# Attention scores of K = 32 in four row groups at once, in place of bf16 parts that pass through DRAM

## The chip, the cores and the metric

The kernel runs on one core of one Trainium2 chip. The metric is the device time of the program in microseconds, the median of several executions. The engines are TensorE (PE, with its weight loads shown apart as PEld), VectorE (DVE), ScalarE (ACT), GpSimd (POOL) and SyncE (SP), which here only issues DMAs. Each engine runs its own instructions in order and waits on semaphores.

## What is computed

Sixteen batches `b` of 128 rows by 256 columns pass through two layers, each of a cross attention and a feed-forward part. The change touches the first attention and the first feed-forward part:

```python
# _L0_xattn_ref: 8 heads of 16 rows each; q is the layer-normed x, k = v = ctx
qh = q.reshape(b * 8, 16, 256); kh = k.reshape(b * 8, 16, 256); vh = v.reshape(b * 8, 16, 256)
qk = jnp.einsum('bdm,bdn->bmn', qh, kh) * scale          # 256 x 256 scores from a contraction of 16
sm = jax.nn.softmax(qk, axis=-1)
ret = jnp.einsum('bmn,bcn->bcm', sm, vh)
# _L0_ffn_ref: a router picks, for each of 16 experts, the 128 rows with the highest gate;
# all experts share one matrix
logits = xf @ router_w + router_b; S = softmax(logits)
G, idx = top_k(S.T, 128); out = tokens @ expert_w + expert_b; y = zeros.at[idx].add(G * out)
x = x + attention(layernorm(x), ctx, ctx); x = x + ffn(layernorm(x))
# then a second attention with a mask, and a feed-forward part over the upper half of the rows
```

A head's scores are needed twice: with `m` on the partitions, to find the maximum over `n`, and transposed, with `n` on the partitions, for the exponentials and the product with the values.

## The kernel before

All engines run programs written out by hand; what waits for what is set by semaphores with constant or counted values. There are four stages. The first (attention and the products for router and expert) is the one the change rewrites; then come the router's softmax and the search for each expert's threshold (15 digits, `find_digit`), and the second layer with its output (`turn`). The last two stages are the same code before and after.

In the first stage the unit is a pair of batches `u` (16 heads, `STEPS`). `load_stage` brings x and ctx of a pair. `stats_q`, `root_q` and `scale_q` norm x into `qn`. Since q and k are split into three bf16 parts each (`high_k`, `rest_k`, `mid_k`, `low_k`, the same for q, on ACT and POOL), a product of 16 rows becomes six products: the parts go to DRAM (`write_k_parts`, `write_q_parts`) and come back, stacked six times 16 = 96 rows deep (`load_stacks`, into `k_stack` and `q_stack`, three slots). `scores` (L1045) multiplies 96 rows with 128 columns by 256 columns in bf16, twice per head; DVE's `maximum` (L544) finds the maxima of 2 x 256 scores. `max_t` transposes the maxima of a batch, `neg_high` and `neg_low` make two bf16 parts of their negatives, and `load_neg_max` writes these by DMA into rows 96 and 97 of `q_stack`. `scores_t` (L1059) then makes the transposed scores, less their maxima, from 98 rows; ACT's `exponential` (L881) follows, and every four heads `values` (L1074) makes eight fp32 products with 32 columns of weights each, in four column groups.

On PE the scores of pair u+1 alternate head by head with the transposed scores of pair u; two banks of PSUM serve each. After the values, DVE turns the result (`turn_over`, `invert`, `normalize`, `turn_back`), POOL adds x (`add_x1`) and norms it (`stats_1`, `scale_rows`), `xn_t` transposes it and `yw` (L1103) multiplies by 272 columns: 256 of the expert's matrix, 16 of the router's. DVE takes both from PSUM (`take_yw`, L586).

Of the kernel before, what the change touches and what calls it, by code (L numbers as in the profile page):

```python
# [14 lines left out]
P = 128  # L15
NB = 16
# [5 lines left out]
STEPS = 2 * NH  # L22
# [9 lines left out]
QROWS = 6 * C  # L32
K_PARTS = (0, 1, 2, 0, 1, 0)
Q_PARTS = (0, 0, 0, 1, 1, 2)
STACK_LOADS = 16 * (len(K_PARTS) + len(Q_PARTS))
SROWS = QROWS + 2
GROUP = 4
# [5 lines left out]
def build_program(nc, x, ctx_2048, mask, router_w, router_b, expert_w, expert_b,  # L43
                  w_r, b_r, w1, b1, w2, b2, out):
    with ExitStack() as stack:
# [10 lines left out]
        q_parts_dram = nc.dram_tensor("q_parts_dram", (NU, 3, NH, C, 2 * D), BF16, kind="Internal").ap()  # L56
        k_parts_dram = nc.dram_tensor("k_parts_dram", (NU, 3, NH, C, 2 * D), BF16, kind="Internal").ap()


        xs = sb("xs", [P, NB, D])  # L60
        ctx = sb("ctx", [P, NB, D])
        ctx_stage = sb("ctx_stage", [P, 2, D])
        x_stage = sb("x_stage", [P, 2, D])
        x_new = sb("x_new", [P, 2, D])
        x_new3 = sb("x_new3", [P, 2, D])
        vt = sb("vt", [P, NB, 2, P])

        values_ones = sb("values_ones", [P, 2, 2, NH // 2, 2, Q])
        y = sb("y", [P, NB, D])
        q_stack = sb("q_stack", [P, SLOTS, NH, 2, D], BF16)  # L70
        k_stack = sb("k_stack", [P, SLOTS, NH, 2, D], BF16)
        probs_more = ctx[:, 0:8, :].rearrange("p (s b) n -> p s (b n)", s=4)
        probs = sb("probs", [P, 4, 512])
# [6 lines left out]
        q_rest = sb("q_rest", [P, 2 * D])  # L80
        q_parts = sb("q_parts", [P, 3, 2 * D], BF16)
        k_rest = sb("k_rest", [P, 2 * D])
        k_parts = sb("k_parts", [P, 3, 2 * D], BF16)
        row_max = sb("row_max", [P, 2, 2, NH])
        neg_max = sb("neg_max", [NH, 2, 2, D], BF16)
# [27 lines left out]
        work_p = sb("work_p", [P, 2], I32)  # L113
        free_f = sb("free_f", [P, P])
# [6 lines left out]
        ones_bf = sb("ones_bf", [2, 2 * D], BF16)  # L121
# [47 lines left out]
        zg = q_stack[:, 0].rearrange("p h b n -> p (h b n)").bitcast(F32).rearrange("p (k t) -> p k t", k=2)  # L169
        w1s = k_stack[:, 0].rearrange("p h b n -> p (h b n)").bitcast(F32).rearrange("p (k f) -> p k f", k=2)  # L170
        w2s = k_stack[:, 1].rearrange("p h b n -> p (h b n)").bitcast(F32).rearrange("p (k n) -> p k n", k=NF)
# [8 lines left out]
        score_bank = [bank("score_bank0"), bank("score_bank1")]  # L180
        scoret_bank = [bank("scoret_bank0"), bank("scoret_bank1")]
        pv_bank = [bank("pv_bank0"), bank("pv_bank1")]
        first_score_bank = score_bank + pv_bank
        t0_bank = bank("t0_bank")
        t1_bank = bank("t1_bank")


        c_bank, d_bank = score_bank, scoret_bank
        hid_bank, y_bank, put_bank = pv_bank, t0_bank, [t1_bank, t0_bank]
        pick_t_psum = t1_bank[:, 0:P // 2].bitcast(BF16)  # L190

        names = """passed kept w_ones x_loaded ctx_loaded staged parts_written stacks_loaded w_small w_big mask_loaded
        iota_done ident_done consts_done ones_done k_high k_rest k_mid k_split q_ready q_high q_rest q_mid q_split stats_q var_q root_q
        var1 root1 values_ready norm_step bn1
        scores_ready max_done scorest_ready exp_done pv_done max_t ctx_t vt_done neg_hi neg_done
        x1_done stats1 xn_ready xn_t xnt_copied yw_ready yw_done
# [5 lines left out]
        neg_loaded = [sem("s_neg_loaded0"), sem("s_neg_loaded1")]  # L202
# [9 lines left out]
        def head_of(j):  # L212

            return 2 * (j % GROUP) + (j % NH) // GROUP

        def probs_of(j):
            return (probs if j % 8 < GROUP else probs_more)[:, j % GROUP, :]

# [7 lines left out]
        def _(sp):  # L226
# [3 lines left out]
            def load_stage(u):  # L230
                if not is_first(u):
                    sp.wait_ge(s["ctx_t"], u)
                    sp.wait_ge(s["k_split"], u)
                    sp.wait_ge(s["q_split"], u)
                sp.dma_start(ctx_stage[:, :, :], ctx_rows[:, bass.ds(2 * u, 2), :]).then_inc(s["staged"], 16)
                sp.dma_start(x_stage[:, :, :], x_rows[:, bass.ds(2 * u, 2), :]).then_inc(s["staged"], 16)

            def load_x(u):
                sp.dma_start(xs[:, bass.ds(2 * u, 2), :], x_rows[:, bass.ds(2 * u, 2), :]).then_inc(s["x_loaded"], 16)

            def write_k_parts(u):
                sp.wait_ge(s["k_split"], u + 1)
                for part in range(3):
                    sp.dma_start(k_parts_dram[u, part].rearrange("h d n -> (h d) n"),
                                 k_parts[:, part, :]).then_inc(s["parts_written"], 16)

            def write_q_parts(u):
                sp.wait_ge(s["q_split"], u + 1)
                for part in range(3):
                    sp.dma_start(q_parts_dram[u, part].rearrange("h d n -> (h d) n"),  # L250
                                 q_parts[:, part, :]).then_inc(s["parts_written"], 16)

            def load_stacks(u, reused):
                slot = u % SLOTS
                wait_apart(sp, s["parts_written"], 96 * (u + 1))
# [1067 lines left out]
```

## Time and profile before

| | us |
|---|---|
| median of 3 executions | 424.42 (424.06 to 428.87) |
| the profiled execution | 428.23 |
| its span, first to last instruction | 426.4 |

| engine | busy us | share of the span |
|---|---|---|
| PE | 285.6 | 67% |
| PEld | 190.4 | 45% |
| DVE | 262.9 | 62% |
| ACT | 164.3 | 39% |
| POOL | 140.3 | 33% |

The profiled execution lasts 0.9% longer than the median, and 1.8 us more than its own span. Busy time of PE is that of records, which overlap; a record of a matmul runs from its start to its modelled end, so a single one is longer than the step to the next. One fp32 matmul leaves two records (and two weight loads), a bf16 matmul or a transpose leaves one. PE's clock has two levels, 1.2 and 2.4 GHz; the granted clock is shown as 0.5 and 1.0. At the start of the span the view shows 1.0 throughout, but the records up to the first value group have the lengths of the low level (1.94 us for a group that takes 1.07 us later).

### The profile page before, as it was taken

To read this page: it belongs to the slowest core of one execution; us is meant where nothing else is said; L and a number is where in the kernel's file an instruction comes from. 1 tells how busy PE (TensorE), PEld (TensorE's weight loads), DVE (VectorE), ACT (ScalarE), POOL (GpSimd) and SP (SyncE) were. 2 spreads that over 40 slices of the span, in tenths; PEclk is the share of its full clock that TensorE was granted. 3 is DMA by queue.
4 is the path that set the end of the run, shared out by engine and by line. 5 is a ranking of instruction groups with operands and counts; after the bars stand their busy time and mean duration, and the time that the engine had idled before them with its cause. 6 is when DMAs were issued, how large, how long until landed. Compare 5 with 4: busy or idle time off the path is not lost. (4 is left out here: it accounts for less than half of the span.)

```text
span 426.4 us, 7527 instructions
## 1 busy us (share of the span) xinstructions
PE 285.6 (67%) x1872; PEld 190.4 (45%) x1872; DVE 262.9 (62%) x882; ACT 164.3 (39%) x395; POOL 140.3 (33%) x266
## 2 busy tenths in 40 slices
PE   1143875846957957758589772100459999999996
PEld 0011433523624524425336331000337988888884
DVE  5856384464744744855548443888467888877631
ACT  3100552535424524426235440322112565445621
POOL 1103426555374473565213532000133323333200
PEclk9999996698876965988959896555555999999999
DMA  2899496491871943924900019000000000000001
GB/s 90 197 219 115 135 204 111 126 136 39 168 94 64 172 60 103 165 66 85 127 2 2 3 36 357 0 1 0 0 2 0 1 27 25 25 0 25 25 27 49
DMA packets 35882, 32.87 MB, mean 77 GB/s; under 512 B 4834, under 2 KB 35474, under 8 KB 35858
## 3 DMA queue, kind: packets, MB, share of 16 engines
q1 hardware_dynamic: 35346, 32.47, 37.1%
q10 hardware_dynamic: 512, 0.13, 0.2%
q8 instruction: 9, 0.15, 0.1%
q14 instruction: 15, 0.12, 0.1%
HBM read 24.02 MB, written 8.39 MB: 76 GB/s over the span
## 5 line engine op out<-in xcount | busy, mean ns | idle before, releaser
L544 DVE TENSOR_REDUCE row_max<-score_bank 128x2 f32<-128x512 f32 x112 | 75.3, 679 | 83.8 <-PE score_bank L1045 83.6
L1059 PE MATMUL scoret_bank<-q_stack,k_stack 98*128 98x256 bf16 (+1 forms) x256 | 59.9, 326 | 55.4 <-DMA q_stack<-neg_max 34.5
L1045 PE MATMUL score_bank<-k_stack,q_stack 96*128 (+1 forms) x240 | 56.3, 326 | 12.0 <-DMA q_stack<-q_parts_dram 9.7
L1059 PEld LDWEIGHTS scoret_bank<-q_stack,k_stack 98*128 98x128 bf16 (+1 forms) x256 | 26.3, 111 | 74.7 <-issue 52.2
L881 ACT ACTIVATE probs<-scoret_bank 128x512 f32<-128x512 f32 x64 | 35.9, 585 | 44.1 <-PE scoret_bank L1059 43.9
L881 ACT ACTIVATE ctx<-scoret_bank 128x512 f32<-128x512 f32 x64 | 36.5, 598 | 28.4 <-PE scoret_bank L1059 17.2
L359 POOL TENSOR_SCALAR var_eps<-mv 128x1 f32<-128x1 f32 x48 | 9.1, 190 | 103.7 <-DVE mv L749 70.5
L1045 PEld LDWEIGHTS score_bank<-k_stack,q_stack 96*128 (+1 forms) x240 | 23.5, 110 | 39.1 <-issue 14.5
L1201 PE MATMUL pv_bank<-q_stack,k_stack 128*128 (+1 forms) x256 | 36.1, 285 | 0.4 <-ACT q_stack L1021 0.4
L1201 PEld LDWEIGHTS pv_bank<-q_stack,k_stack 128*128 128x128 f32 x256 | 33.8, 201 | 1.3 <-issue 0.9
L361 POOL TENSOR_TENSOR rstd<-var_eps,minus_half 128x1 f32<-128x1 f32 x48 | 26.5, 552 | 8.8 <-POOL var_eps L359 8.8
L1283 PE MATMUL t_bank<-k_stack,probs 128*128 128x256 f32 x128 | 29.4, 382 | 0.0
L1283 PEld LDWEIGHTS t_bank<-k_stack,probs 128*128 128x128 f32 x128 | 23.7, 190 | 2.9
L381 POOL TENSOR_TENSOR x_new<-attended,xs 128x256 f32<-128x256 f32 x16 | 11.6, 728 | 39.0 <-DVE attended L574 39.0
L1074 PE MATMUL pv_bank<-ctx,values_ones 128*32 128x256 f32 x256 | 22.3, 478 | 1.0 <-ACT ctx L881 1.0
L1103 PE MATMUL t_bank<-wr_moving,xnt 128*128 128x272 f32 x64 | 22.1, 476 | 0.9 <-ACT xnt L922 0.9
L1074 PE MATMUL pv_bank<-probs,values_ones 128*32 128x256 f32 x256 | 22.1, 474 | 0.0
L1015 ACT ACTIVATE probs<-pv_bank,b1s 128x128 f32<-128x128 f32 x64 | 17.6, 379 | 11.8 <-PE pv_bank L1201 11.7
L887 ACT ACTIVATE neg_max<-t_bank 8x256 bf16<-8x256 f32 x16 | 6.0, 372 | 39.8 <-PE t_bank L1083 39.8
L996 ACT COPY xnt<-score_bank 128x256 f32<-128x256 f32 x16 | 6.0, 372 | 39.0 <-PE score_bank L1222 39.0
L388 POOL TENSOR_SCALAR xn<-x_new,mv,rstd 128x256 f32<-128x256 f32 x16 | 19.6, 1224 | 3.2 <-issue 2.8
L1090 PE MATMUL t_bank<-ident,ctx_stage 128*128 128x128 f32 x32 | 8.5, 422 | 15.7 <-DMA x_stage<-in_x_dram 15.7
(188 smaller groups left out, 548.2 us busy)
## 6 DMA issues: line engine op xcount, KB each, us to landing
k_stack<-k_parts_dram SPq DMA_DIRECT2D x48, 128.0 KB, 4.4
q_stack<-q_parts_dram SPq DMA_DIRECT2D x48, 128.0 KB, 7.0
k_parts_dram<-k_parts SPq DMA_DIRECT2D x24, 128.0 KB, 1.8
q_parts_dram<-q_parts SPq DMA_DIRECT2D x24, 128.0 KB, 1.8
ctx_stage<-in_ctx_dram SPq DMA_DIRECT2D x8, 256.0 KB, 2.7
x_stage<-in_x_dram SPq DMA_DIRECT2D x8, 256.0 KB, 3.3
xs<-in_x_dram SPq DMA_DIRECT2D x8, 256.0 KB, 7.7
ctx<-in_ctx_dram SPq DMA_DIRECT2D x1, 2048.0 KB, 8.2
```

Source lines behind the costliest of these rows:

```text
L361: pool.tensor_tensor(dst, work, minus_half[:, 0:dst.shape[1]], ALU.pow).then_inc(s[ready], 1)
L381: pool.tensor_tensor(x_new[:, i, :], attended[:, i, :], xs[:, b, :], ALU.add).then_inc(s["x1_done"], 1)
L388: pool.tensor_scalar(xn[:, i, :], x_new[:, i, :], mv[:, i, 0:1], rstd[:, i:i + 1], ALU.subtract, ALU.mult).then_inc(s["xn_ready"], 1)
L544: dve.tensor_reduce(row_max[:, i, :, head_of(h)], score_bank[h % 2][:, :].rearrange("p (m n) -> p m n", m=2), AX.X, ALU.max).then_inc(s["m ...
L881: act.activation(probs_of(j), scoret_bank[j % 2][:, :], ACT.Exp).then_inc(s["exp_done"], 1)
L1015: act.activation(hid[:, h, :], hid_bank[h // 4][:, (h % 4) * P:(h % 4 + 1) * P], ACT.Gelu_apprx_tanh, bias=b1s[:, h:h + 1]).then_inc(s["f_ ...
L1045: ins = pe.matmul(to[:, m * D:(m + 1) * D], q_stack[0:QROWS, slot, h, b_in, m * P:(m + 1) * P], k_stack[0:QROWS, slot, h, b_in, :], start= ...
L1059: ins = pe.matmul(scoret_bank[j % 2][:, k * D:(k + 1) * D], k_stack[0:SROWS, slot, h, b_in, k * P:(k + 1) * P], q_stack[0:SROWS, slot, h, ...
L1074: ins = pe.matmul(pv_bank[i][pair * Q:(pair + 1) * Q, odd * D:(odd + 1) * D], values_ones[:, i, k, pair, odd, :], probs_of(j - GROUP + 1 + ...
L1103: ins = pe.matmul(t1_bank[:, 0:D + NE], xnt[:, i, k, :], wr_moving[:, k, :], start=(k == 0), stop=(k == 1))
L1201: ins = pe.matmul(hid_bank[h // 4][:, (h % 4) * P:(h % 4 + 1) * P], w1s[:, k, h * P:(h + 1) * P], zg[:, k, bass.ds(P * t, P)], start=(k == ...
L1283: ins = pe.matmul(y_bank[:, 0:D], hid[:, h, :], w2s[:, h, :], start=(h == 0), stop=(h == NF - 1))
```

## The change

The bf16 parts, their way through DRAM and the stacks are gone, and so is the row of negated maxima that came by DMA. x and ctx are loaded once each into `xs` and `ctx`, all at the start, and the loops are unrolled. The unit is a period of one batch, cut into four blocks of two heads.

A head's 16 rows lie with its neighbour's 16 rows in one row group of 32. `split_q` multiplies `qn` by a column of ones and zeros (`low`, `high`), once for each neighbour, so the product over 32 rows gives one head and adds zeros for the other. `scores` is now an fp32 matmul of 32 rows with 128 columns by 256 columns. `split_k` does not zero the neighbour's rows of k but sets them to one; and `subtract_maxima` subtracts from `q_half` the transposed maxima, which `maximum` has put into one of the neighbour's columns of `row_max` (zeros elsewhere). So the transposed scores come out less their maxima. In a block, PE issues the scores of two heads ten heads ahead and the transposed scores of the two heads at hand: four row groups, four banks of PSUM, first all four for `m` = 0, then all four for `m` = 1. Three banks serve the scores and three the transposed scores; one bank each is left for the values and for all transposes.

The router's product (`route`, 16 columns) stays in the first stage; the expert's product (256 columns) is moved out of it: nine batches into the last periods, seven behind `total` of the first seven digits of the search. ACT copies the results (`take_y`) and POOL adds the bias, 16 times.

```diff
-            def scores(to, u, b_in, h, free):
-                    ins = pe.matmul(to[:, m * D:(m + 1) * D],
-                                    q_stack[0:QROWS, slot, h, b_in, m * P:(m + 1) * P],
-                                    k_stack[0:QROWS, slot, h, b_in, :], start=True, stop=True)
+            def scores(t, m):
+                b = t // NH
+                ins = pe.matmul(score_bank[t % BANKS][:, m * D:(m + 1) * D],
+                                q_half[row_group(t), b % SLOTS, halves(t), m * P:(m + 1) * P],
+                                ctx[row_group(t), b, :], start=True, stop=True)
+            def before_scores(t):
+                b, g = t // NH, t // GROUP
+                if t % GROUP == 0:
+                    pe.wait_ge(s["half_ready"], g + 1)
+                if t % NH == 0:
+                    pe.wait_ge(ctx_loaded[load_of(b)], 16)
+                if t >= 2:
+                    pe.wait_ge(s["max_done"], t - 1)
...
+            for period in range(-FILL, NB + DRAIN):
+                for block in range(GROUP):
+                    t = NH * period + 2 * block
+                    ahead = t + S_LEAD
+                    for m in range(2):
+                        if 0 <= ahead < STEPS:
+                            if m == 0:
+                                before_scores(ahead)
+                            scores(ahead, m)
+                            scores(ahead + 1, m)
+                        if 0 <= t < STEPS:
+                            if m == 0:
+                                before_scores_t(t)
+                            scores_t(t, m)
+                            scores_t(t + 1, m)
+                    if block == 0 and is_batch(period - 3):
+                        xn_t(period - 3)
+                    if block == 1 and is_batch(period + 1):
+                        max_t(2 * period + 2)
+                    if block == 1 and is_batch(period - 1):
+                        values(2 * period - 1)
+                    if block == 2 and is_batch(period - 3):
+                        route(period - 3)
+                    if block == 2 and is_batch(period + 2):
+                        ctx_t(period + 2)
+                    if block == 3 and is_batch(period + 1):
+                        max_t(2 * period + 3)
+                    if block == 3 and is_batch(period):
+                        values(2 * period)
...
+            def subtract_maxima(g):
+                dve.wait_ge(s["max_t"], g + 1)
+                to = q_half[:, b % SLOTS, half, :]
+                dve.tensor_tensor(to, to, t_bank[:, 0:D], ALU.subtract).then_inc(s["q_final"], 1)
...
             for n in range(HIGH_DIGITS):
                 total(n)
+                if TAIL_EXPERTS + n < NB:
+                    expert(TAIL_EXPERTS + n)
...
             for n in range(HIGH_DIGITS):
                 count_sign(n, n + 1, st_high)
+                if TAIL_EXPERTS + n < NB:
+                    take_y(TAIL_EXPERTS + n)
```

The first place is PE in the middle of the first stage. Before, scores and transposed scores alternate head by head, two matmuls each, and of one half batch these are the rows:

```order
L1045 MATMUL score_bank<-k_stack,q_stack 128x256 x2
L1059 MATMUL scoret_bank<-q_stack,k_stack 128x256 x2
L1045 MATMUL score_bank<-k_stack,q_stack 128x256 x2
L1059 MATMUL scoret_bank<-q_stack,k_stack 128x256 x2
L1045 MATMUL score_bank<-k_stack,q_stack 128x256 x2
L1059 MATMUL scoret_bank<-q_stack,k_stack 128x256 x2
L1074 MATMUL pv_bank<-ctx,values_ones 32x256 x8
```

Now, at the same place, with blocks 1, 2 and the start of 3 of one period (L827 scores, L835 transposed scores, L904 maxima, L869 values, L922 router, L912 ctx):

```order
L827 MATMUL score_bank<-ctx,q_half 128x256 x2
L835 MATMUL scoret_bank<-q_half,k_half 128x256 x2
L827 MATMUL score_bank<-ctx,q_half 128x256 x2
L835 MATMUL scoret_bank<-q_half,k_half 128x256 x2
L904 MATMUL t_bank<-ident,row_max 128x128 x2
L869 MATMUL pv_bank<-probs,values_ones 32x256 x8
L827 MATMUL score_bank<-ctx,q_half 128x256 x2
L835 MATMUL scoret_bank<-q_half,k_half 128x256 x2
L827 MATMUL score_bank<-ctx,q_half 128x256 x2
L835 MATMUL scoret_bank<-q_half,k_half 128x256 x2
L922 MATMUL t_bank<-wr_moving,xnt_all 128x16 x2
L912 MATMUL t_bank<-ident,ctx 128x128 x2
```

A pair of rows L827 and L835 is now one half of a block, of two heads each at one `m`, in four row groups; the number of score matmuls is the same, and each is fp32, so has two records where it had one. The transposes and the router's product stand between blocks.

The second place is ACT in the first seven digits of the threshold search. Before, seven counts (`signs`) stood one behind the other there; now a copy of an expert's product stands between any two of them:

```order
L763 ACTIVATE signs,count<-st_high,cand 128x256
L734 COPY y<-score_bank 128x256
L763 ACTIVATE signs,count<-st_high,cand 128x256
L734 COPY y<-score_bank 128x256
L763 ACTIVATE signs,count<-st_high,cand 128x256
L734 COPY y<-score_bank 128x256
```

So the count of the next digit is queued behind a copy that waits for the expert's product on PE.

## Rows read from the trace of the kernel before

**Rows 1.** Busy time by stage: length, PE, PEld, DVE, ACT, POOL, clock, DMA, GB/s.

```profile
0.00:42.80 42.80, 10.86 (x43) 4.78 (x44) 27.25 (x63) 8.19 (x13) 7.17 (x17) 1.00 0.78 155
42.80:263.70 220.90, 161.30 (x1142) 89.98 (x1142) 120.90 (x275) 94.06 (x188) 99.88 (x154) 0.82 0.53 105
263.70:301.14 37.44, 4.58 (x24) 3.02 (x24) 31.47 (x185) 9.47 (x31) 0.00 (x0) 0.50 0.08 24
301.14:426.40 125.26, 108.89 (x664) 92.57 (x664) 83.30 (x360) 52.54 (x163) 33.28 (x96) 0.88 0.05 17
```

**Rows 2.** Waits of the whole span: us in total, times, longest.

```profile
DVE row_max L544 <- PE score_bank L1045: 83.6, 51, 5.2
PE scoret_bank L1059 <- DMA q_stack<-neg_max: 34.5, 7, 6.8
```

**Rows 3.** Timeline (start, length), PE, first and last of 32 value groups.

```profile
49.73 1.94 PE L1074 MATMUL pv_bank<-probs,values_ones 128*32 128x256 f32 x16
...
252.22 1.07 PE L1074 MATMUL pv_bank<-ctx,values_ones 128*32 128x256 f32 x16 [0.96 <-ACT ctx L881]
```

**Rows 4.** Timeline, PE around a value group at clock 1.0.

```profile
226.50 0.38 PE L1059 MATMUL scoret_bank<-q_stack,k_stack 98*128 98x256 bf16 x2
226.81 1.07 PE L1074 MATMUL pv_bank<-ctx,values_ones 128*32 128x256 f32 x16
227.81 0.39 PE L1045 MATMUL score_bank<-k_stack,q_stack 96*128 96x256 bf16 x2
```

**Rows 5.** Two fp32 matmuls in two row groups, and plain ones (page, part 5).

```profile
405.82 0.70 PE L1239 MATMUL t_bank<-taken_out,pick_t 64*128 64x256 f32 x4
...
405.81 0.30 PEld L1239 LDWEIGHTS t_bank<-taken_out,pick_t 64*128 64x128 f32 x4
...
L1283 PE MATMUL t_bank<-k_stack,probs 128*128 128x256 f32 x128 | 29.4, 382 | 0.0
```

**Rows 6.** Groups by line, DVE: busy us, mean ns, idle before.

```profile
L544 DVE TENSOR_REDUCE row_max<-score_bank 128x2 f32<-128x512 f32 x112 | 75.3, 679 | 83.8 <-PE score_bank L1045 83.6
...
L555 DVE STREAM_TRANSPOSE across<-pv_bank 128x512 f32<-128x512 f32 x16 | 11.3, 707 | 3.4 <-PE pv_bank L1074 3.4
...
L578 DVE BATCH_NORM_STATS2 st<-x_new 128x6 f32<-128x256 f32 x16 | 6.7, 419 | 2.7 <-POOL x_new L381 2.7
L586 DVE TENSOR_TENSOR y<-t_bank,eb_rows 128x256 f32<-128x256 f32 (+1 forms) x16 | 6.7, 418 | 10.1 <-PE t_bank L1103 10.1
```

**Rows 7.** Groups by line, ACT and POOL.

```profile
L881 ACT ACTIVATE ctx<-scoret_bank 128x512 f32<-128x512 f32 x64 | 36.5, 598 | 28.4 <-PE scoret_bank L1059 17.2 <-PE pv_bank L1074 11.1
...
L388 POOL TENSOR_SCALAR xn<-x_new,mv,rstd 128x256 f32<-128x256 f32 x16 | 19.6, 1224 | 3.2 <-issue 2.8 <-POOL rstd L361 0.4
...
L922 ACT COPY xnt<-t_bank 128x256 f32<-128x256 f32 x16 | 5.8, 361 | 21.3 <-issue 13.3 <-PE t_bank L1097 8.0
```

**Rows 8.** Timeline, one digit of the search on PE and ACT.

```profile
268.92 0.16 PE L1182 MATMUL t_bank<-count,same_expert 128*128 128x3 bf16 x1 [1.94 <-DVE equal L689]
...
269.58 0.51 ACT L980 ACTIVATE signs<-st_high,cand 128x256 f32<-128x256 f32 x1 [1.17 <-DVE cand L699]
...
270.62 0.17 PE L1182 MATMUL t_bank<-count,same_expert 128*128 128x3 bf16 x1 [1.54 <-DVE equal L689]
```

**Rows 9.** Timeline, PE at clock 0.5: fp32 matmuls, two of 272 and two of 256 columns.

```profile
260.95 2.18 PE L1103 MATMUL t_bank<-wr_moving,xnt 128*128 128x272 f32 x4 [0.46 <-ACT xnt L922]
...
309.86 2.02 PE L1264 MATMUL score_bank<-ctx,attn_t 128*128 128x256 f32 x4
```

**Rows 10.** Timeline, DVE at the start: identity, first and last constant, first maxima.

```profile
2.81 0.29 DVE L487 TENSOR_SCALAR ident<-free_f,part_f 128x128 f32<-128x128 f32 x1
...
11.40 0.28 DVE L524 TENSOR_SCALAR earlier<-free_f,part_f 128x128 f32<-128x128 f32 x1
...
13.85 0.35 DVE L536 SCALAR_TENSOR_TENSOR earlier_batch<-free_hi,part_hi,same_expert 128x128 bf16<-128x128 f32 x1
...
28.08 1.29 DVE L635 TENSOR_REDUCE row_max<-score_bank 128x512 f32 x2 [4.33 <-PE score_bank L1045]
```

More of the change, by code:

```diff
@@ L21 @@
 NU = NB // 2
-STEPS = 2 * NH
+STEPS = NB * NH
+GROUP = 4
+S_LEAD = 10
+BANKS = 3
+FILL, DRAIN = 3, 3
 NE = 16
@@ new lines, in exponential, with split_q, split_k @@
+                act.activation(probs[:, t % (2 * GROUP), :], scoret_bank[t % BANKS][:, :], ACT.Exp).then_inc(s["exp_done"], 1)
+            def split_q(b, half):
+                if b >= SLOTS:
+                    act.wait_ge(s["scorest_ready"], NH * (b - SLOTS + 1))
+                act.wait_ge(s["q_ready"], b + 1)
+                act.mul(q_half[:, b % SLOTS, half, :], qn[:, b % 2, :], (low, high)[half][:, 0:1]).then_inc(s["half_ready"], 1)
+            def split_k(b, half):
+                if b >= 2:
+                    act.wait_ge(s["scorest_ready"], NH * (b - 1))
+                act.wait_ge(ctx_loaded[load_of(b)], 16)
+                act.activation(k_half[:, b % 2, half, :], ctx[:, b, :], ACT.Identity, bias=(high, low)[half][:, 0:1],
+                               scale=(low, high)[half][:, 0:1]).then_inc(s["kh_ready"], 1)
@@ new lines, in _ @@
+            act.wait_ge(s["halves_done"], 1)
+            for period in range(-FILL, NB + DRAIN):
+                for j in range(NH):
+                    t = NH * period + j
+                    if 0 <= t < STEPS:
+                        exponential(t)
+                    if j == 0 and is_batch(period - 3):
+                        take_xnt(period - 3)
+                    if j == 1 and is_batch(period + 2):
+                        split_q(period + 2, 0)
+                    if j == 2 and is_batch(period + 2):
+                        split_q(period + 2, 1)
+                    if j == 3 and is_batch(period + 1):
+                        split_k(period + 1, 0)
+                    if j == 4 and is_batch(period + 2):
+                        take_vt(period + 2)
+                    if j == 5 and is_batch(period + 1):
+                        split_k(period + 1, 1)
+                    if j % 2 == 1 and 0 <= tail_expert(period, j // 2) < TAIL_EXPERTS:
+                        take_y(tail_expert(period, j // 2))
@@ new lines, in max_t @@
+            def max_t(g):
+                b, half = g // 2, g % 2
+                pe.wait_ge(s["max_done"], GROUP * (g + 1))
+                if half == 0:
+                    if b >= 1:
+                        pe.wait_ge(s["q_final"], g)
+                    if is_batch(b - 4):
+                        pe.wait_ge(s["xnt_copied"], b - 3)
+                    elif b == 0:
+                        pe.wait_ge(s["vt_done"], 1)
+                else:
+                    pe.wait_ge(s["q_final"], g)
+                    if is_batch(b + 1):
+                        pe.wait_ge(s["vt_done"], b + 2)
+                    if is_batch(b - 4):
+                        pe.wait_ge(s["lg_done"], b - 3)
```

711 lines of the change are left out of this document (213 added, 498 removed).

## The prediction, made before the changed kernel ran

> **What bounds the kernel now.** I read the stages first [rows 1]. Four stretches make the 426.4 us: 42.8 us of filling, 220.9 us of attention, 37.4 us of threshold search, 125.3 us for the second layer. The change rewrites the first two and adds work to the third. In the attention stage no engine is full: DVE is busy 120.9 of 220.9 us, ACT 94, POOL 100, PE 161 by records. So I went on to the waits [rows 2]. DVE waits 83.6 us for scores, and PE 34.5 us in 7 pieces, up to 6.8 us each, for the row of negated maxima that comes by DMA. The stage is bound by a ring: scores, maxima, transpose, two bf16 parts, DMA, transposed scores, exponentials; with two banks each, PE can't run ahead of it. The ring's pace is read from the value groups [rows 3]: the first of 32 starts at 49.73 us, the last at 252.22 us, so 31 steps of 6.53 us, **13.1 us a batch**. DVE's first score maxima are only at 28.08 us [rows 10], behind parts, DRAM and the way back.
>
> **The clock.** The mean grant is 0.82 in the attention stage [rows 1]. The same value group takes 1.94 us at 1.2 GHz and 1.07 us at 2.4 GHz [rows 3]. In the search, where PE is busy for 4.6 of 37.4 us, the grant is 0.50 throughout; in the second layer, busy for 109 of 125 us, it is 0.88 [rows 1]. So PE's stops cost twice, and a denser PE should be granted more.
>
> **A block of scores.** This is the unknown price. Serial, an fp32 record of 256 columns takes 0.23 us (29.4 us for 128) [rows 5]; a block has 8 matmuls, 16 records, so 3.7 us. If four row groups run at once, it is four waves. Two nearest rows. Value groups have the same 16 records in four column groups and take 1.07 us [rows 4], where serial records would need 3.7 us. And the one product that uses row groups, L1239, two fp32 matmuls on rows 0 to 63 and 64 to 127 into two banks, takes 0.70 us for four records, its four weight loads 0.30 us together [rows 5]. Serial it would be three steps of 0.23 and a last record of 0.38, so 1.07 us. Both products and their loads overlap. I take 0.70 + 2 x 0.22 = **1.15 us a block** at the high clock, and 1.94 + 0.1 (wider weights) = 2.05 us at the low. The bounds are 1.15 and 3.7 us. Changing between array shapes costs little: the values start 0.31 us behind the start of the last pair of bf16 matmuls, and 0.22 us of that is the pair itself [rows 4]; about 0.1 us a change.
>
> The Trainium skill (TensorE: Matmul & The Clock Gate, "Measured speedup vs the span model") has four row tiles of 32 rows at 3.07 times one, not 4. The trace has no four row groups. By that figure a wave would be 0.28 us, a block 1.4 us, and the time about 8 us above my sum.
>
> **A batch in the new ring.** DVE's own work: 8 maxima of 0.65 (two take 1.29) [rows 10] are 5.2 us; statistics for q and for x, 0.42 plus 0.33 each for the aggregate and its wait (estimate), 1.5 us; turning the values back, 0.71 + 0.2 + 0.4 + 0.4, 1.7 to 1.8 us; two subtractions of 256 columns from PSUM at the 0.42 of L586, 0.85 us; logits 0.2 us [rows 6]. Sum **9.5 us**. ACT: 8 exponentials of 0.60 and six operations like the 0.36 of L922, 7.0 us [rows 7]. POOL had 99.9 us for 16 batches, 6.2 each [rows 1], and loses the bf16 work. So DVE comes nearest.
>
> Do the waits let it run full? PE may start a block when the first maximum of the block before is done. From that point DVE has 1.4, 1.8, 1.8 and 1.9 us of other work in blocks 0 to 3, and PE needs 0.07 + 1.15 + 0.05 us for the next scores, if nothing stands between. Between block 1 and 2 PE has `max_t` and the values (0.4 + 1.1), between 3 and 0 again; and the second `max_t` must wait for DVE's logits, about 0.7 us. That makes the steps 2.1, 2.5, 2.4 and 3.0 us: **10.0 us a batch**, 2.5 a block.
>
> At the low clock the steps are 2.9, 4.5, 3.0 and 4.5 us (2.05 + 0.07 + 0.7 where DVE answers, plus 1.7 where the values stand between): 14.8 us a batch.
>
> **The sum.** *Start.* DVE runs its constants before the first statistics: identity done at 3.1 us, and the run from 11.40 to 14.2 us before now comes next [rows 10], so about 6.6 us. Statistics 0.75, the root about 1.1 (estimate, two short POOL operations and two handovers), scaling 1.22 as in L388 [rows 7], two `split_q` 0.8, handovers: PE starts at 10.9 us, first scores at 12.9 us (28.1 before). The loads of batch 0, issued first of all, are taken as landed by then; were they later, the start would move with them. *Fill.* Eight blocks at the low clock, without value groups between, 2.9 each: 36.1 us. *Batch 1,* when value groups begin and PE gets dense, still low: 14.8, so 50.9. *Then* 51 blocks at 2.5: 127.5, so 178.4. *Drain:* five blocks with only transposed scores, 1.9 to 2.5 each, 10.9; the last exponentials 1.4; so the last values start at 190.7. *Tail:* before, the router's logits were complete 11.5 us after the start of the last values (252.22 to 263.7) [rows 1, 3]. The last product falls from 272 to 16 columns, 2.18 us [rows 9] to perhaps half, but an expert's product stands ahead of it, so I leave 11.5: **202.2 us**, where it was 263.7.
>
> *Search.* A digit takes 1.70 us (268.92 to 270.62) [rows 8], PE at the low clock [rows 1]. After `total`, PE now makes an expert's product, 2.02 us there [rows 9]; ACT's copy follows at +0.06 for 0.36 [rows 7]; only behind it can the next digit's signs run, 0.51 + 0.17 with the reading of the sum [rows 8], and the next `total` needs them. So 0.1 + 2.02 + 0.06 + 0.36 + 0.06 + 0.68 = 3.28 us where it was 1.70, and seven digits pay it: **+11.1 us**, so 48.5 for the stage. (At the high clock it would be +4; PE is too idle there.) POOL's 16 bias additions start when it has nothing else and lie beside the search.
>
> *Second layer:* the same instructions with other bank names, 125.3 us [rows 1].
>
> 202.2 + 48.5 + 125.3 = 376.0 us of span against 426.4, so 50.4 less. The profiled execution had 428.23; from the median of 424.42, **374 us**.
>
> **What is hidden.** The loads have no reader waiting after the first; were they late, batch 0 or 1 would wait 2 to 4 us once. `split_q` and `split_k` lie a period ahead; their 1.5 us of ACT would count if ACT were above 10 us. Unrolled loops drop the register instructions; I give neither that nor fetching the longer programs a price.
>
> **Rivals.**
> 1. *The forecast,* 374 us (355 to 392), 0.70.
> 2. *The search hides the experts,* since PE's clock stays high or ACT's copy lands earlier: 363 to 367 us, 0.08. Against it, PE idles through the softmax ahead.
> 3. *Weight loads of the four groups queue.* If four of them took 0.43 us, twice a wave, a block is 2.0 us, the steps sum to 12.5, 14 batches pay 2.5: 409 us, 0.08. For it: nothing shows four. Against: L1239's loads overlap.
> 4. *PE's clock stays at 1.2 GHz in the attention stage.* Then 51 more blocks take 14.8/4: 13 x 4.8 = 62 us more, 436 us, **slower**, 0.07. For it: a mean grant of 0.82 is 36% of the stage at the low level, although PE was busy for 161 of 221 us by records [rows 1]. It decides from about 10 of 13 batches at low clock on. Against: the waits of up to 6.8 us for DMAs [rows 2] are gone, and at the low clock PE is itself the slowest, so always busy.
> 5. *Row groups don't overlap at K = 32,* the change doesn't do what it says: block 3.7, steps 4.5, 5.1, 4.5, 5.4: 19.5 a batch, about 505 us, slower, 0.05. Against: L1239.
> The remaining 0.02 is for a stall I don't see.
>
> **The numbers.** The likeliest is 374; its own range 355 to 392 has the hidden experts at its lower end and the 3.07 at its upper half. The range is 354 to 409: it takes in rivals 1, 2 and most of 3, and leaves 4 and 5 out. About 2% is what a measurement here can tell from no change (416 to 433 us): faster 0.86, same 0.02, slower 0.12.
>
> **What would show it.** Right: value groups 10 us a batch apart, DVE busy over 90% from 60 to 180 us; score records in fours, a block near 1.15 us; first maxima near 13 us; logits complete near 202 us; the first seven digits 3.3 us apart, the other eight 1.7; the second layer unchanged. Wrong: waves of 0.4 us or more, PE clock 0.5 beyond 60 us, DVE waiting for scores over 1 us a block, PE waiting for `q_final` or for the bank of transposes, or digits at their old pace.

## The result, and the profile after

| | before | after |
|---|---|---|
| median, us | 424.57 (419.13 to 428.87, 10 executions) | 359.83 (359.03 to 361.29, 10) |
| ratio to before | 1 | 0.852, interval 0.848 to 0.856 |
| span of the profiled execution, us | 426.4 | 359.5 |

The forecast was 374 us, its range 354 to 409. First the four stages of after (length, then busy time of PE, PEld, DVE, ACT, POOL, the clock column, DMA share, GB/s), cut where [rows 1] cuts before:

```profile
0.00:37.05 37.05, 23.23 (x119) 13.61 (x119) 18.67 (x51) 10.55 (x21) 10.36 (x23) 1.00 0.62 196
37.05:187.68 150.63, 136.06 (x1647) 83.46 (x1646) 123.98 (x279) 101.02 (x214) 76.25 (x131) 1.00 0.01 2
187.68:234.40 46.72, 18.14 (x52) 10.72 (x52) 32.55 (x184) 11.35 (x38) 9.60 (x14) 0.51 0.00 1
234.40:359.50 125.10, 108.75 (x664) 92.24 (x664) 83.25 (x361) 52.65 (x163) 33.27 (x96) 0.88 0.05 17
```

The router's logits are complete at 187.68 us in place of 263.7, 76.0 us earlier (forecast 61.5). The search gives 9.3 us back (forecast 11.1), the second layer is unchanged.

The waits of after (us in total, times, longest):

```profile
DVE row_max L409 <- PE score_bank L827: 24.5, 25, 6.0
...
PE score_bank L827 <- DVE row_max L409: 11.2, 20, 0.9
```

Against [rows 2], DVE's 83.6 us of waiting for scores have become 24.5, PE's 34.5 us for a DMA are gone, and now each of the two waits a little for the other. One block and the value group behind it, timeline of PE (start, length):

```profile
99.76 0.48 PE L827 MATMUL score_bank<-ctx,q_half 32*128 32x256 f32 x2
99.77 0.48 PE L835 MATMUL scoret_bank<-q_half,k_half 32*128 32x256 f32 x2
100.05 0.41 PE L827 MATMUL score_bank<-ctx,q_half 32*128 32x256 f32 x2
...
100.27 0.41 PE L827 MATMUL score_bank<-ctx,q_half 32*128 32x256 f32 x2
...
100.53 0.38 PE L835 MATMUL scoret_bank<-q_half,k_half 32*128 32x256 f32 x2
101.15 0.41 PE L904 MATMUL t_bank<-ident,row_max 128*128 128x128 f32 x2 [0.24 <-DVE logits L455]
101.49 1.07 PE L869 MATMUL pv_bank<-probs,values_ones 128*32 128x256 f32 x16
102.49 0.48 PE L827 MATMUL score_bank<-ctx,q_half 32*128 32x256 f32 x2
...
104.49 0.48 PE L827 MATMUL score_bank<-ctx,q_half 32*128 32x256 f32 x2 [0.49 <-DVE row_max L409]
...
106.94 0.48 PE L827 MATMUL score_bank<-ctx,q_half 32*128 32x256 f32 x2
...
108.94 0.48 PE L827 MATMUL score_bank<-ctx,q_half 32*128 32x256 f32 x2
```

Sixteen records go in four waves of four, two of L827 and two of L835 in each; the second and third waves start 0.22 us apart (100.05, 100.27), and the block is over at 100.91 us, after 1.15 us: the price taken. The starts of blocks, 99.76, 102.49, 104.49, 106.94 and 108.94 us, make steps of 2.73, 2.00, 2.45 and 2.00 us, so a batch takes 9.18 us. In such a batch, from 98.92 to 108.10 us, PE is busy for 8.41 us and DVE for 8.32 us.

### The profile page after: what moved, and what is told of

It is laid out like the page before. It is cut to its first block and busy times, and to the rows that moved or that the text cites. A ratio compares the mean times of both kernels' runs of the same rounds, so it can differ in the third digit from the quotient of the medians.

```text
span 359.5 us, 7897 instructions
## 1 busy us (share of the span) xinstructions
PE 286.2 (80%) x2480; PEld 200.0 (56%) x2480; DVE 258.5 (72%) x873; ACT 175.6 (49%) x435; POOL 129.5 (36%) x263
## 5 line engine op out<-in xcount | busy, mean ns | idle before, releaser
L409 DVE TENSOR_REDUCE row_max<-score_bank 128x2 f32<-128x512 f32 x128 | 86.1, 685 | 27.2 <-PE score_bank L827 24.5
L709 ACT ACTIVATE probs<-scoret_bank 128x512 f32<-128x512 f32 x128 | 74.1, 599 | 46.9 <-PE scoret_bank L835 46.6
L827 PE MATMUL score_bank<-ctx,q_half 32*128 32x256 f32 x512 | 81.0, 436 | 19.4 <-DVE row_max L409 11.2
L835 PE MATMUL scoret_bank<-q_half,k_half 32*128 32x256 f32 x512 | 76.2, 417 | 0.6 <-ACT probs L709 0.5
L827 PEld LDWEIGHTS score_bank<-ctx,q_half 32*128 32x128 f32 x512 | 50.6, 203 | 43.1 <-issue 29.8
L835 PEld LDWEIGHTS scoret_bank<-q_half,k_half 32*128 32x128 f32 x512 | 45.8, 192 | 2.1 <-ACT probs L709 1.1
L869 PE MATMUL pv_bank<-probs,values_ones 128*32 128x256 f32 x512 | 34.9, 391 | 0.0
L1079 PE MATMUL t_bank<-w2s,probs 128*128 128x256 f32 x128 | 29.4, 382 | 0.0
L1079 PEld LDWEIGHTS t_bank<-w2s,probs 128*128 128x128 f32 x128 | 23.7, 190 | 2.9
L930 PE MATMUL score_bank<-wr_moving,xnt_all 128*128 128x256 f32 x64 | 23.4, 510 | 0.0
L285 POOL TENSOR_SCALAR qn<-xs,mv,rstd_q 128x256 f32<-128x256 f32 x16 | 19.6, 1224 | 3.8 <-POOL rstd_q L277 3.8
L298 POOL TENSOR_SCALAR xn<-xs,mv,rstd 128x256 f32<-128x256 f32 x16 | 19.6, 1224 | 3.3 <-issue 2.9
L869 PEld LDWEIGHTS pv_bank<-probs,values_ones 128*32 128x32 f32 x512 | 13.5, 110 | 11.8 <-issue 6.1
L904 PE MATMUL t_bank<-ident,row_max 128*128 128x128 f32 x64 | 14.7, 314 | 3.0 <-DVE logits L455 3.0
```

The lines of the kernel that those rows point to most:

```text
L285: pool.tensor_scalar(qn[:, i, :], xs[:, b, :], mv0[:, i, 0:1], rstd_q[:, i:i + 1], ALU.subtract, ALU.mult).then_inc(s["q_ready"], 1)
L298: pool.tensor_scalar(xn[:, i, :], xs[:, b, :], mv[:, i, 0:1], rstd[:, i:i + 1], ALU.subtract, ALU.mult).then_inc(s["xn_ready"], 1)
L409: dve.tensor_reduce(row_max[:, b % 2, half, :, column], score_bank[t % BANKS][:, :].rearrange("p (m n) -> p m n", m=2), AX.X, ALU.max).the ...
L709: act.activation(probs[:, t % (2 * GROUP), :], scoret_bank[t % BANKS][:, :], ACT.Exp).then_inc(s["exp_done"], 1)
L827: ins = pe.matmul(score_bank[t % BANKS][:, m * D:(m + 1) * D], q_half[row_group(t), b % SLOTS, halves(t), m * P:(m + 1) * P], ctx[row_grou ...
L835: ins = pe.matmul(scoret_bank[t % BANKS][:, m * D:(m + 1) * D], k_half[row_group(t), b % 2, halves(t), m * P:(m + 1) * P], q_half[row_grou ...
```

## Experiments

Times are medians of the program, to be held against the two medians of the kernel after, 359.2 and 359.8 us; spans are those of the profiled executions.

### Do the row groups make the difference?

```diff
         def row_group(t):
-            return slice(t % GROUP * Q, t % GROUP * Q + Q)
+            return slice(0, Q)
```

> All score products of the first stage read rows 0 to 31 (every head is computed from head 0 or 1's rows, so the attention is another one; the instructions, sizes, banks and waits are the same). My theory: the four products of a wave overlap only because they lie in four row groups. Then 16 records run one after the other, a block goes from 1.15 to about 3.7 us, a batch from 9.2 to about 19, the time from 360 to about 490 us. Rival: the gain comes from the removed DMAs and the higher clock, and the products would be hidden behind the maxima anyway: under 400 us.

Measured 762.25 us. A wait would not explain it; the records do (timeline of PE):

```profile
200.45 1.94 PE L869 MATMUL pv_bank<-probs,values_ones 128*32 128x256 f32 x16
...
204.19 1.91 PE L835 MATMUL scoret_bank<-q_half,k_half 32*128 32x256 f32 x4
205.89 1.91 PE L827 MATMUL score_bank<-ctx,q_half 32*128 32x256 f32 x4
```

Four records take 1.70 us from start to start, 0.43 us each: one after the other, and at the length of the low clock. That it is the clock, and not something else in products of one row group, is shown by the value groups: the edit doesn't touch them, and they take 1.94 us here where they take 1.07 in the kernel after. That pace lasts from 11.3 to 576.3 us, all score products included, with PE busy without a break. So two effects were in the change, overlap and clock. At one and the same low level, 16 records need 6.8 us here (4 x 1.70) and four waves of 0.43 us, 1.7 us, in the fill of the kernel after: a factor of 4.0. Taken from the first start to the last end it is less, 2.08 against 7.19 us or 3.5, since the last record's own length counts in both. The Trainium skill (TensorE: Matmul & The Clock Gate, "Measured speedup vs the span model") gives 3.07 for four row tiles of K = 32 with 512 columns. From start to start, the runs here give the full four with 256 columns.

The same with two row groups, to part overlap from clock:

```diff
-            return slice(t % GROUP * Q, t % GROUP * Q + Q)
+            return slice(t % 2 * Q, t % 2 * Q + Q)
```

> Each head takes one of two row groups in place of four; as with one group, the data of the other two is left out of the products, so the scores are those of other heads. With one row group a record of 256 columns came every 0.43 us, the pace of the low clock, although the clock column read 1.00. Two explanations. A: the low pace comes from products that fill only a quarter of the array, and half of it is not enough either: 8 steps of 0.43 us are 3.4 us a block, 4.3 to 4.6 us with the values between, about 16 us a batch, 460 us in all. B: with two groups PE runs at its high pace: 8 steps of 0.215 us, 1.7 us a block, which with the step to the next block of 0.5 to 0.9 us and the values gives 11 us a batch, about 395 us.

Two executions took 441.2 and 456.2 us. The trace is of the longer one, and shows both levels in one stage (timeline of PE):

```profile
124.93 1.06 PE L827 MATMUL score_bank<-ctx,q_half 32*128 32x256 f32 x4
125.78 1.06 PE L835 MATMUL scoret_bank<-q_half,k_half 32*128 32x256 f32 x4
...
163.23 0.59 PE L827 MATMUL score_bank<-ctx,q_half 32*128 32x256 f32 x4
163.66 0.59 PE L835 MATMUL scoret_bank<-q_half,k_half 32*128 32x256 f32 x4
```

Four records now take 0.85 us at the low level and 0.43 us at the high: pairs overlap fully, a factor of 2. But the high level came only at 162.7 us, 151 us after the first scores; in the last 137 of them PE had no pause at all. A batch took 20.5 to 21.9 us before that and 11.8 us after. Neither explanation holds whole: A's total came out because A's pace held for more than half of the stage, and B's pace for the rest. With four groups and three banks, in six traces of kernels without added products, the high level came between 32.5 and 38.5 us. What decides the moment isn't settled by these runs; that it came later the fewer row groups were in use is what they show, with one trace for two groups and one for a single group.

### Does the order of the products matter?

Both `m` of a head together, in place of two heads of one `m`; the transposed scores likewise:

```diff
-                    for m in range(2):
...
-                            scores(ahead, m)
-                            scores(ahead + 1, m)
...
+                    for h in range(2):
...
+                            for m in range(2):
+                                scores(ahead + h, m)
...
```

> The same products in the same row groups, but both m of a head stand together, so that neighbours in the order share a row group (heads in the order group, group, next group, next group). Theory A, starts in program order: the second product of a head waits for the first and holds up the next head, five steps of 0.43 us and 0.27, so 2.4 us a block, about 14 us a batch, 415 us. Theory B, the products of free row groups go ahead: 1.15 us a block, 360 us.

Measured 359.47 us, no change. The records still start in fours (timeline of PE):

```profile
101.14 0.37 PE L827 MATMUL score_bank<-ctx,q_half 32*128 32x256 f32 x1
101.15 0.37 PE L835 MATMUL scoret_bank<-q_half,k_half 32*128 32x256 f32 x1
101.17 0.37 PE L827 MATMUL score_bank<-ctx,q_half 32*128 32x256 f32 x1
101.18 0.37 PE L835 MATMUL scoret_bank<-q_half,k_half 32*128 32x256 f32 x1
101.35 0.37 PE L827 MATMUL score_bank<-ctx,q_half 32*128 32x256 f32 x1
```

So a row group whose products stand next to each other in the program doesn't hold the other three up within a block.

### What does the third bank do?

`BANKS` is 3; here scores and transposed scores use two of them, and PE waits for one maximum more and, in the same way, for one exponential more:

```diff
-                    pe.wait_ge(s["max_done"], t - 1)
+                    pe.wait_ge(s["max_done"], t)
```

> The scores and the transposed scores rotate over two banks each in place of three; PE then waits for both maxima (and both exponentials) of the block before. Theory: the third bank lets PE start a block while DVE still does the second maximum; without it a step is at least 1.3 + 0.07 + 1.15 + 0.05 = 2.6 us, a batch about 11.2 in place of 9.2 us, the time about 388 us. Rival: DVE is full anyway, and reordering a wait by one maximum costs under 5 us.

Measured 420.7 us, nearly the time before. Its longest sum of waits on PE:

```profile
PE score_bank L827 <- DVE row_max L409: 49.6, 53, 1.7
```

PE and DVE take turns: DVE, too, waits 80.4 us for scores in all. The value groups come 6.22 us apart on average ((236.0 - 43.2)/31; 4.47 us after), and with the longer stops the clock falls: between 46 and 220 us the records go back to the low length nine times, once about every batch, for 33 us in all. Five times the first of them stands right behind a wait of PE for DVE such as this one, four times one block later:

```profile
124.81 0.80 PE L827 MATMUL score_bank<-ctx,q_half 32*128 32x256 f32 x2 [0.99 <-DVE row_max L409]
```

If those 33 us would take half as long at the high level (an estimate), 45 of the 61 us are left for the lost overlap. So the expectation of 388 us missed twice. It had left the clock out, and its step of 2.6 us was too short: from 112.91 to 122.21 us, at the high level, the blocks start 2.88, 3.20 and 3.22 us apart.

### Which engine sets the batch?

Half of the maxima's columns are left out (`[:, :, 0:P]` on L409):

> The maxima on DVE run over 128 of the 256 columns of each score row, so half of that computation is left out and the maxima are those of half the columns. A maximum falls from 0.685 us by 0.27 us (half of 512 columns at 0.53 us per 512), eight in a batch, so DVE's work per batch falls by 2.1 us. Theory A, DVE alone sets the batch of 8.95 us: 13 batches give back 2.1 us each, 27 us, and the time is about 333 us. Theory B, PE is nearly as full (18.4 of 20 us by records, and between blocks 1 and 3 it never waits): only the waits that PE has for DVE (0.5 us between blocks 0 and 1, 0.24 us at the transposed maxima) go, 0.5 to 0.8 us a batch, so 7 to 10 us, about 351 us, and DVE then shows 2 us of waits for scores per batch.

Measured 352.44 us (351.0 to 353.1). And half of the product with the values (`for k in range(1)` on L869):

> Half of the product with the values is left out on PE: 8 of 16 records in each value group, 0.5 us a group by its 1.07 us length, two groups a batch. Theory A, DVE alone sets the batch: PE only waits longer, under 4 us in all, about 357 us. Theory B, PE and DVE are both near the limit and a value group stands between two blocks on the path: up to 0.9 us a batch over 15 batches, so 5 to 12 us, 348 to 355 us. If the lighter PE should lose its high clock, the time would rise instead, as it did in the kernel with one row group.

Measured 350.83 us (350.3 to 355.9). The same 100 us of the three kernels, in the order after, half maxima, half values (columns as in the table by stage):

```profile
60.00:160.00 100.00, 91.50 (x1180) 55.33 (x1182) 90.25 (x206) 72.36 (x153) 54.50 (x96) 1.00 0.01 2
```

```profile
60.00:160.00 100.00, 97.08 (x1226) 59.10 (x1222) 69.90 (x212) 75.17 (x159) 55.25 (x97) 1.00 0.01 2
```

```profile
60.00:160.00 100.00, 89.06 (x1062) 54.07 (x1060) 92.68 (x217) 77.83 (x162) 56.94 (x102) 1.00 0.01 2
```

With less DVE work, PE fills up to 97 of 100 us and the steps between value groups fall from 4.47 us (4.45 in the second profile of the kernel after) to 4.24 us ((166.0 - 34.7)/31); with less PE work DVE is at 92.7 and the step is 4.14. A theory in which DVE alone sets the batch would have 333 us for the first and 357 for the second. Both engines are near their limits, and taking from either gives 7 to 9 us.

### Does a warm start help?

```diff
+            for _ in range(24):
+                pe.matmul(pv_bank[:, 0:P], ident[:, :], ident[:, :], start=True, stop=True)
```

> 24 products of the identity with itself run on PE before the first batch, while it waits for x, ctx and the statistics; their result is overwritten. PE is idle there until 11.3 us and its clock stays low until 38.5 us. Theory A, what PE did before decides its clock: blocks of the fill then take 1.15 us in place of 2.08, and each of eight blocks gets up to 0.7 us shorter until DVE sets the pace: 3 to 7 us less, about 354 us. Theory B, the clock goes low again in the gaps of the fill before the first value groups, or does not go up: no change within 0.5 us, or 1 to 2 us more if the products delay the first transposes.

Measured 358.15 us (357.4 to 359.1), 1.0 to 1.7 less than the kernel after, whose own executions spread from 359.0 to 361.3. Timeline of PE:

```profile
11.28 1.13 PE L827 MATMUL score_bank<-ctx,q_half 32*128 32x256 f32 x8 [0.42 <-ACT q_half L715]
13.19 1.13 PE L827 MATMUL score_bank<-ctx,q_half 32*128 32x256 f32 x8 [0.78 <-DVE row_max L409]
15.20 2.08 PE L827 MATMUL score_bank<-ctx,q_half 32*128 32x256 f32 x8 [0.87 <-DVE row_max L409]
```

What PE did before does matter: the first two blocks take 1.13 us. Behind two waits of 0.8 to 0.9 us the third takes 2.08 again, and the fill stays low until 31.1 us. Both theories hold in part: the first in that earlier products of PE raised the clock, the second in that it fell again in the gaps, and only two blocks gain.

### The copy behind the expert's product

```diff
-                if TAIL_EXPERTS + n < NB:
-                    take_y(TAIL_EXPERTS + n)
+                if n > 0:
+                    take_y(TAIL_EXPERTS + n - 1)
...
+            take_y(NB - 1)
```

The last copy then stands behind all fifteen digits.

> ACT copies an expert's product one digit later, so that the count of the next digit no longer stands behind a copy that waits for PE. If the wait for the copy is what makes a digit 3.07 us, then a digit becomes the longer of PE's product (2.05 us plus the count's 0.16 us) and the old chain (1.70 us plus a copy of 0.36 us): 2.1 to 2.3 us, so 0.8 to 0.95 us less for each of 7 digits, 5.5 to 6.5 us in all, about 354 us. The rival: the product itself on PE, at the low clock, holds up the next count's product, and the digit stays near 3 us: no change. That happens only if the next count came less than 2.05 us after the last, which the old chain of 1.70 us would, so a part of the gain is lost in any case.

Measured 351.61 us, 7.6 to 8.2 less. First one digit of the kernel after, PE and ACT, then of this one:

```profile
195.77 0.37 ACT L734 COPY y<-score_bank 128x256 f32<-128x256 f32 x1 [2.62 <-PE score_bank L930]
196.03 0.51 ACT L763 ACTIVATE signs<-st_high,cand 128x256 f32<-128x256 f32 x1
...
196.69 0.19 PE L977 MATMUL pv_bank<-count,same_expert 128*128 128x3 bf16 x1 [0.96 <-ACT signs L763]
...
199.76 0.19 PE L977 MATMUL pv_bank<-count,same_expert 128*128 128x3 bf16 x1 [0.96 <-ACT signs L763]
```

```profile
191.30 0.16 PE L978 MATMUL pv_bank<-count,same_expert 128*128 128x3 bf16 x1 [1.94 <-DVE equal L517]
...
191.32 2.06 PE L931 MATMUL score_bank<-wr_moving,xnt_all 128*128 128x256 f32 x4
...
191.96 0.51 ACT L763 ACTIVATE signs<-st_high,cand 128x256 f32<-128x256 f32 x1 [1.17 <-DVE cand L527]
...
193.17 0.21 PE L978 MATMUL pv_bank<-count,same_expert 128*128 128x3 bf16 x1
```

The signs now run beside the product, and the first six digits are 1.7 to 1.9 us apart. That is below the 2.1 expected, for two reasons. The first two steps, 1.87 and 1.92 us, are still at the low level: the expectation took the product by its length, 2.05 us, but the next count's product starts 1.85 us behind its start (191.32 to 193.17). After 195 us PE, with shorter pauses, has its high clock back, and the product that starts at 196.89 us takes 1.11 us. The stretch of seven digits takes 13.84 us where it was 21.44, and 13.01 before the change.

### Together, and a filled fill

The late copy, the warm start, and `prepare_mask` on DVE moved behind the last batch's statistics:

```diff
+                    if j == 5 and period == NB + 2:
+                        prepare_mask()
...
-                if period == NB:
-                    prepare_mask()
```

> The three gains at once: ACT's copy of an expert's product one digit later (8 us less when alone), 24 products of the identity before the first batch (3.8 us less of span when alone), and the preparation of the second layer's mask on DVE moved behind the statistics of the last batch (2.3 us stood ahead of them on the path; not run alone). They touch different stretches, the fill, the tail and the search, so they should add up: 360 less 8, 2 to 4 and 2, about 347 us. The rival: the mask work only moves on the path to the softmax, which DVE does too, and gives nothing, 349 us.

Measured 350.38 us (348.25 to 351.08), more than either theory had. In the kernel after, the mask stands ahead of the statistics (timeline of DVE); here it stands behind them:

```profile
180.25 2.27 DVE L460 TENSOR_REDUCE valid<-mask_u 128x16 f32<-128x2048 uint8 x1
182.44 0.40 DVE L445 BATCH_NORM_STATS2 st<-xs 128x6 f32<-128x256 f32 x1
```

```profile
176.26 0.43 DVE L445 BATCH_NORM_STATS2 st<-xs 128x6 f32<-128x256 f32 x1 [0.95 <-POOL xs L290]
...
179.90 2.27 DVE L460 TENSOR_REDUCE valid<-mask_u 128x16 f32<-128x2048 uint8 x1
182.09 0.15 DVE L455 TENSOR_TENSOR logits<-t_bank,eb_rows 128x16 f32<-128x16 f32 x1
```

From the start of the last record of values to `lg_max` it is 9.8 us in place of 11.3. That is 1.5 us and not 2.3, as the last logits now wait for the mask. The profiled spans differ by 11.2 us (346.4 against 357.6), the medians by only 8.8, no more than 1.2 below the late copy alone.

> As the one before, and three more products of the identity after each block of the fill, in the gaps where PE waits for the maxima. With the 24 products alone the clock was up at 11.3 us and down again by 15.2 us, and rose for good only near 31 us. Theory A: with the gaps filled the clock stays up, a block of the fill is then 2.0 to 2.7 us by DVE's maxima in place of 2.9, and the first values come near 30 us in place of 33.9: 3 to 4 us less, about 343 us. Theory B: the added products (6 records of 0.11 to 0.16 us, 0.7 to 1 us a block) lie on the path or the clock falls all the same: no gain, or up to 3 us more, 347 to 350 us.

With three more products behind each block of the fill, three of five executions took 344.6 to 345.3 us and two 353.6; the trace is of one of the longer (span 351.8). Timeline of PE:

```profile
11.30 1.13 PE L828 MATMUL score_bank<-ctx,q_half 32*128 32x256 f32 x8 [1.35 <-ACT q_half L715]
12.36 1.60 PE L957 MATMUL pv_bank<-ident 128*128 128x128 f32 x6
13.89 2.08 PE L828 MATMUL score_bank<-ctx,q_half 32*128 32x256 f32 x8
```

In this execution the clock fell by 13.9 us although PE had no gap since 11.3 us (its last wait, 1.35 us, lies before that), and rose at 33 us; meanwhile the added products, at the low clock, lay on the path, and the first values came at 39.2 us. Of the three short ones there is no trace, but their mean granted clock is on record: 0.916 to 0.920, against 0.891 in the two long. Over 350 us that is some 19 us more at the high level (an estimate), as much as the low stretch from 13.9 to 33 us. So the first theory came out in three executions, about 2 us above its 343; the other two took longer than the second allowed.

### Before the change: is the DMA of the maxima the whole ring?

The row of negated maxima is left out of the kernel before, with its DMA, the waits for it and its two rows in the transposed scores:

```diff
-                for part in range(2):
-                    act.dma_start(q_stack[QROWS + part:QROWS + part + 1, u % SLOTS, :, i, :],
-                                  neg_max[:, i, part, :]).then_inc(neg_loaded[i], 16)
```

> The kernel before without the DMA of the negated maxima into the stack and without the waits for it; the transposed scores use 96 rows and no maxima are subtracted (the softmax then has other rounding and range; everything else runs). Theory: the ring of the kernel before is bound by that DMA and by the low clock that its stops bring; of 34.5 us of PE's waits for it most come back: 424 to about 385 us. Rival: the ring is bound by the stacks' way through DRAM, and the time falls by less than 10 us.

Two executions took 397.0 and 403.9 us, so some 25 to 32 us less than the 428.98 beside them, where about 39 were expected; the rival's 10 is ruled out. The mean granted clock of the profiled execution, the longer one, is 0.829, as it was 0.828 before, so no gain by the clock shows there. PE then waits elsewhere:

```profile
PE score_bank L1042 <- DMA q_stack<-q_parts_dram: 34.8, 7, 9.9
```

Seven waits, the same sum as in [rows 2], now for the stacks that come through DRAM; before, the waits for those were 9.7 us. Taking away one transfer brought the next one forward; the change, which takes away both, gained more than twice as much.

## Why the prediction was right, and where it was off

The sign, the mechanism and most terms held; the sum was 14 us too long. Of the span it was 16.5 us (376.0 against 359.5), 14.5 of them up to the router's logits.

- **A block of scores,** 1.15 us at the high clock, 2.05 at the low: measured 1.15 and 2.08. A wave of four costs one record.
- **Start and fill.** PE at 10.9 us, measured 11.29; first maxima 12.9, measured 13.39. A table load on ACT (1.28 us, from 9.43 to 10.72 us), unpriced, was on that path, and other terms were a little shorter. Eight blocks at the low clock: 36.1 us forecast, the first values at 37.05.
- **The clock's rise** was put a batch too late. "Batch 1, when value groups begin and PE gets dense, still low: 14.8" failed: the high level came at 38.3 us, and these four blocks took 9.6 us (the third value group starts at 46.66). That is 5.2 us. (The prediction's four steps add up to 14.9, not 14.8.)
- **Why the clock rises** was not known. The prediction inferred that "a denser PE should be granted more", and held against rival 4 that at the low clock PE is "always busy". With one row group PE was busy for all of 565 us and stayed at the low level. So that the high level came early with four groups, on which 51 of the forecast's blocks rest, was in part luck.
- **The batch** of 10.0 us was the mis-sized term: 9.18 us measured, over 12.75 batches 10.4 us. The steps were forecast 3.0, 2.1, 2.5, 2.4 and are 2.73, 2.00, 2.45, 2.00. One cause is the wait of `max_t` for DVE's logits, 0.7 us in the sum, 0.24 us measured at L904. The other is that DVE's work was added up by lengths, 9.5 us, while an operation follows the last before its length is over:

```profile
98.92 0.69 DVE L409 TENSOR_REDUCE row_max<-score_bank 128x2 f32<-128x512 f32 x1
99.53 0.71 DVE L421 STREAM_TRANSPOSE across<-pv_bank 128x512 f32<-128x512 f32 x1
100.16 0.66 DVE L409 TENSOR_REDUCE row_max<-score_bank 128x2 f32<-128x512 f32 x1
```

  Start to start the first two are 0.61 and 0.63 us apart, 0.08 us less than their lengths, and the 19 operations of a batch, from 98.92 us on, add up to 9.41 us of lengths but keep DVE busy for only 8.32 us. The forecast's 9.5 was right as a sum of lengths and 1.1 us too long as time of the engine. "DVE busy over 90% from 60 to 180 us" came true up to 160 us, at 90.25, with PE at 91.5; to 180 us it is 84.6%, as the drain began earlier. The forecast had only DVE near its limit, the two halved kernels show both.
- **Tail** 11.5 us from the last values, measured 12.0 (175.72 to 187.68). Within it the mask preparation stood on DVE's way, which wasn't foreseen.
- **Search.** A digit with an expert 3.28 us, measured 3.07: the signs start before the copy's length is over (195.77 + 0.37 against 196.03). Seven digits at +1.58 were to cost 11.1; six cost 1.37 each, and the seventh 0.26, because the step to the low digits already took 2.81 us before (279.12 to 281.93 us). That makes 8.4. "POOL's 16 bias additions ... lie beside the search" was off by 0.8 us. Beside them the softmax on DVE is slower: its scaling by the sums takes 1.00 us where the same operation took 0.43, and its subtraction of the maxima 0.61 where it took 0.43. That POOL's additions are the cause is inferred from their lying side by side; no run leaves them out:

```profile
187.06 5.17 POOL L324 TENSOR_TENSOR y<-y,eb_rows 128x256 f32<-128x256 f32 x7
...
189.97 1.00 DVE L497 TENSOR_TENSOR logits<-logits,lg_inv 128x256 f32<-128x256 f32 x1
```

- **Second layer** 125.3 us, measured 125.1.
- **Rivals.** Rival 3 (weight loads queue) fell: the waves are 0.22 us apart. Rival 4 (the clock stays low) didn't come about with four row groups, but it was a real danger: with two it held for more than half of the stage, with one for nearly all of it. Rival 5 fell: groups overlap at K = 32, by the full factor. Its price, a block of 3.7 us, took the high clock for granted, and with one group the block was 6.8 us and more.

## What to carry to other kernels

Where a contraction fills only 32 rows, put products in all four row groups: here it gave four times the pace, and with fewer groups in use the high clock came some 125 us later, or only at the end of the stage. The row groups alone would not have done it: with two banks the new kernel took 420.7 us and with two row groups 441 to 456, so without either it is hardly faster, or slower, than the kernel before. When one engine's wait is removed, take the work of both partners of the ring from start to start of their operations, not from their lengths, and expect the two to come near their limits together. An in-order engine that copies what another has just been asked for should do so one step later: that one edit gave back 7.6 of the 9.3 us that the search had lost.

## What was not expected of the hardware

- **The clock column and the records can disagree.** In the kernel with one row group the column reads 1.00 from 100 to 200 us, while each record has the length of the low level:

```profile
100.00:200.00 100.00, 100.00 (x296) 67.68 (x296) 24.39 (x52) 20.11 (x41) 14.85 (x26) 1.00 0.00 0
```

  The same holds for the first 37 us after the change. Start to start of records, 0.43 or 0.22 us for 256 columns, is the surer reading. (Where the level had been high once, as with the warm start, the column followed: 0.68 and then 0.50 from 11.3 to 30 us.)
- **A PE that is never idle can stay at the low level:** 137 us with two row groups, 565 us with one.
- **The moment of the rise is not fixed.** Two profiles of the kernel after, word for word the same, have it at 38.3 and 32.9 us, and spans of 359.5 and 357.6 us.
